# Identity products at 17 waits of TensorE, and a new order in the placing of rows, in a four-layer attention and FFN kernel

## The chip, the cores and the metric

The kernel runs on one core of a Trainium2 chip. The time is device microseconds of one execution. A core has five engines with a queue each: TensorE (PE, with its weight loads shown as PEld), VectorE (DVE), ScalarE (ACT), GpSimd (POOL) and SyncE (SP, which here issues most DMAs). They meet through semaphores. The granted clock of TensorE is shown as a fraction of full speed: 1.00 and 0.50 are its two levels, 2.4 and 1.2 GHz.

## The reference

The input is x of 8 x 256 rows of 256 values, 2048 rows in all, and a context of 192 values a row. Eight blocks follow, each x = x + block(layernorm(x)): a cosine attention and an FFN of 18 experts (layer 0), a cross attention with 16 heads and a ternary gated FFN (layer 1), a cross attention with 8 heads and a routed FFN (layer 2), and a ternary attention with an up and a down product, f1 and f2, and a routed FFN (layer 3). The last one is

```python
    logits = xf @ Wr + br                      # 2048 x 8
    topk_logits, topk_idx = jax.lax.top_k(logits, 2)
    gates = jax.nn.softmax(topk_logits, axis=1)
    dense_gates = zeros((T, E)).at[arange(T)[:, None], topk_idx].set(gates)
    h = relu(einsum('td,edh->teh', xf, W1) + b1)   # 8 experts, hidden 1024
    y = einsum('teh,eho->teo', h, W2) + b2
    out = einsum('te,teo->to', dense_gates, y)
```

## The kernel before

X, 16 tiles of 128 rows, stays in SBUF from the first stage to the last. The stages run one behind the other: l0_cosine, l0_ffn, l1_xattn, l1_ffn, l2_xattn, l2_ffn, text_side, place_and_route, routed_tiles. The order of each engine's work is written out by hand in the stage's block, and a barrier of all engines stands between two stages, so no engine starts the next stage before all have left the last. Most stages go through four chunks of 512 rows (c = 0 to 3, NC = 4, TPC = 4 tiles in a chunk).

What begins a stage is much the same everywhere. The coefficients of layernorm are worked out on DVE and ACT (L174 to L186), rows are normalised on DVE, ACT or POOL (in l1_xattn and l2_xattn by L1297), turned by TensorE (products with the identity: L1083, L1537, L1756), copied out of PSUM and in the attentions split into a high and a low part (L1301 on DVE, L1414 on POOL for the context); only then comes the first large product (L1094, L1543, L1765). In l2_ffn the products L1773 of a chunk wait for ACT L1844, which copies the results of L1765; turn_last (L1812) turns the rows normalised for the next stage. In text_side three maxima over all rows are found (largest: L2115, L2117), and each sets a scale; the products f1 (L2190) follow the second one.

place_and_route does the down product of layer 3's attention and routes the rows. For a chunk c: scale(c) writes the integers qh from the hidden values (ACT L2413, two halves of 128x2048), down(c) multiplies them (PE L2449, 32 products), add(c) adds to X and takes the statistics (DVE L2507), root and normalise give rows (ACT L2417, L2423), turn(c) turns them (PE L2458), copy_turned copies (ACT L2430), logits(c) multiplies by the router's weights (PE L2467), choose(c) finds the two best experts (DVE L2535 to L2539), count(c) counts the rows before each row (PE L2476 to L2482), place(c) makes slots of the counts (DVE L2548 to L2554), and POOL sends the chunk's rows to their slots in HBM by eight indirect DMAs (L2603), 32 in all. qh has two buffers, so scale(2) waits for down(0), scale(3) for down(1). Ahead of that POOL adds a row to all of X (lifts, L2597), after DVE's shift (L2577). SP loads the second weights of two experts after each scale(c) (L2396, 1 MB each, into the memory that held the hidden values), after down(3) the first weights of the last two experts (L2399, 1 MB each), and stores X in four parts of 512 KB (L2403). tables() works out which tile of slots belongs to which expert. routed_tiles then loads 39 tiles of slots, and for each multiplies by W1 and W2 of its expert (PE L2691, L2703).

## Time and profile before

| | us |
|---|---|
| median of 3 runs | 1616.82 (1614.81 to 1618.86) |
| the profiled execution | 1626.62 |
| its span, first to last instruction | 1624.8 |
| PE busy | 1419.4 (87%) |
| DVE, ACT, POOL busy | 971.6, 792.2, 615.8 |
| mean granted clock of TensorE in it | 0.940 |

The profiled execution is 0.6% longer than the median of the runs. PE is busy for most of the span in every stage but around the stages' starts and in place_and_route (1241.6 to 1327.4 us), where its digits in the 40 slices are low. An engine's busy time is not its worth: an idle PE costs time only where the work behind it waits for it. The granted clock fell to 0.50 fourteen times.

### The profile page before, as it was taken

To read this page: it belongs to the slowest core of one execution; us is meant where nothing else is said; L and a number is where in the kernel's file an instruction comes from. 1 tells how busy PE (TensorE), PEld (TensorE's weight loads), DVE (VectorE), ACT (ScalarE), POOL (GpSimd) and SP (SyncE) were. 2 spreads that over 40 slices of the span, in tenths; PEclk is the share of its full clock that TensorE was granted. 3 is DMA by queue.
4 is the path that set the end of the run, shared out by engine and by line. 5 is a ranking of instruction groups with operands and counts; after the bars stand their busy time and mean duration, and the time that the engine had idled before them with its cause. 6 is when DMAs were issued, how large, how long until landed. Compare 5 with 4: busy or idle time off the path is not lost. (4 is left out here: it accounts for less than half of the span.)

```text
span 1624.8 us, 28154 instructions
## 1 busy us (share of the span) xinstructions
PE 1419.4 (87%) x9234; PEld 1130.7 (70%) x9255; DVE 971.6 (60%) x2369; ACT 792.2 (49%) x1923; POOL 615.8 (38%) x812
## 2 busy tenths in 40 slices
PE   6689999599999999958699999788787539999998
PEld 4478888477777777735477766456554429999997
DVE  4768888955555656548856665455586424444443
ACT  2643444465555555528666565342657414334342
POOL 0238999463344443330254544001522431212222
PEclk9799999799999999989899999999898659999999
DMA  8000213219400000010000000100603721222220
GB/s 289 20 21 19 65 54 124 95 59 312 135 2 1 2 1 1 1 39 1 17 1 1 1 1 27 52 1 0 254 1 102 264 98 31 38 38 36 36 37 8
DMA packets 69261, 92.89 MB, mean 57 GB/s; under 512 B 7160, under 2 KB 60416, under 8 KB 68224
## 3 DMA queue, kind: packets, MB, share of 16 engines
q1 hardware_dynamic: 61968, 82.55, 16.2%
q0 software_dynamic: 7152, 8.55, 3.0%
q8 instruction: 78, 1.28, 0.3%
q14 instruction: 63, 0.52, 0.1%
HBM read 56.35 MB, written 35.63 MB: 57 GB/s over the span
## 5 line engine op out<-in xcount | busy, mean ns | idle before, releaser
L1422 POOL TENSOR_SCALAR XT<-XT,l1x_rs 128x256 f32<-128x256 f32 x256 | 118.4, 482 | 189.7 <-DVE l1x_rs L1306 189.7
L1310 DVE TENSOR_REDUCE l1x_nmax<-bank 128x2 f32<-128x512 f32 x128 | 87.5, 685 | 108.9 <-PE bank L1132 108.9
L1249 ACT ACTIVATE XT<-bank,l1x_nmax 128x256 f32<-128x256 f32 x256 | 118.9, 472 | 68.4 <-DVE l1x_nmax L1310 68.4
L2668 POOL DMA_INDIRECT out_x<-XT x39 | 60.7, 1558 | 237.1 <-DVE XT L2763 229.1
L2691 PEld LDWEIGHTS bank<-XT,l3x_qw 128*128 128x128 f32 x1248 | 147.2, 194 | 3.5 <-issue 0.9
L2691 PE MATMUL bank<-XT,l3x_qw 128*128 128x128 f32 x1248 | 147.7, 277 | 1.0 <-issue 0.5
L2703 PE MATMUL bank<-l3x_wd,CT 128*128 x624 | 141.0, 379 | 0.0
L1144 PE MATMUL bank<-ident,XT 128*128 128x128 f32 x768 | 120.8, 280 | 7.5 <-DVE l2x_pt L1317 3.5
L2703 PEld LDWEIGHTS bank<-l3x_wd,CT 128*128 128x128 f32 x624 | 115.6, 190 | 14.1
L855 DVE SCALAR_TENSOR_TENSOR X<-bank,l0f_gates,X 128x256 f32<-128x256 f32 x288 | 118.9, 474 | 2.6 <-PE bank L776 2.5
L1144 PEld LDWEIGHTS bank<-ident,XT 128*128 128x128 f32 x768 | 84.3, 140 | 41.2 <-POOL XT L1422 20.9
L2738 ACT ACTIVATE CT<-bank,l3x_b 128x128 f32<-128x128 f32 x156 | 44.6, 368 | 126.8 <-PE bank L2691 126.8
L1317 DVE COPY l1x_pt<-bank 128x512 f32<-128x512 f32 x128 | 87.9, 687 | 30.5 <-PE bank L1144 30.5
L810 ACT ACTIVATE l0f_h<-bank 128x512 f32<-128x512 f32 x72 | 43.1, 599 | 127.6 <-PE bank L760 126.0
L2782 DVE TENSOR_SCALAR CT<-bank,l3x_b 128x128 f32<-128x128 f32 x156 | 44.1, 344 | 90.4 <-PE bank L2691 90.2
L774 PE MATMUL bank<-l0f_wdhi,l0f_hhi 128*128 128x256 f32 x288 | 82.9, 288 | 10.1 <-DVE l0f_hlo L846 10.0
L846 DVE TENSOR_TENSOR l0f_hlo<-l0f_h,l0f_hhi 128x512 fp32r<-128x512 f32 x72 | 68.6, 953 | 32.6 <-ACT l0f_hhi L814 32.3
L1422 POOL TENSOR_SCALAR XT<-XT,l2x_rs 128x256 f32<-128x256 f32 x128 | 59.1, 481 | 72.5 <-DVE l2x_rs L1306 72.0
L776 PE MATMUL bank<-l0f_wdhi,l0f_hlo 128*128 128x256 f32 x288 | 81.8, 284 | 0.0
L775 PE MATMUL bank<-l0f_wdlo,l0f_hhi 128*128 128x256 f32 x288 | 81.7, 284 | 0.0
L1310 DVE TENSOR_REDUCE l2x_nmax<-bank 128x2 f32<-128x512 f32 x64 | 43.5, 683 | 60.3 <-PE bank L1132 60.3
L1249 ACT ACTIVATE XT<-bank,l2x_nmax 128x256 f32<-128x256 f32 x128 | 59.4, 472 | 30.0 <-DVE l2x_nmax L1310 29.8
(529 smaller groups left out, 3770.3 us busy)
## 6 DMA issues: line engine op xcount, KB each, us to landing
slots<-blank SPq DMA_DIRECT2D x9, 1987.5 KB, 21.4
l3x_wu<-in_L_ffn_W SPq DMA_DIRECT2D x8, 1024.0 KB
l3x_wd<-in_L_ffn_W SPq DMA_DIRECT2D x8, 1024.0 KB
XT<-slots SPq DMA_DIRECT2D x39, 132.5 KB, 2.1
l0f_wu<-in_L_ffn_upT SPq DMA_DIRECT2D x18, 128.0 KB, 2.1
l0f_wd<-in_L_ffn_downT SPq DMA_DIRECT2D x18, 128.0 KB, 2.3
X<-in_x SPq DMA_DIRECT2D x4, 512.0 KB, 5.6
l0x_later<-in_L_xattn_W_f1T SPq DMA_DIRECT2D x1, 2048.0 KB
```

Of the source, the lines that this page charges most:

```text
L774: pe.matmul(y, h_hi[:, c % 2, w], wd_r[s][0][:], start=True, stop=False)
L775: pe.matmul(y, h_hi[:, c % 2, w], wd_r[s][1][:], start=False, stop=False)
L776: last = pe.matmul(y, h_lo[:, c % 2, w], wd_r[s][0][:], start=False, stop=True)
L846: dve.tensor_tensor(h_lo[:, c % 2, :], h[:, c % 2, :], h_hi[:, c % 2, :].bitcast(F32), ALU.subtract).then_inc(lo_done, 1)
L855: dve.scalar_tensor_tensor(X[:, t, :], YB[c % 2 * 2 + j // 2][:, j % 2 * D:(j % 2 + 1) * D], gates[:, t, e:e + 1], X[:, t, :], ALU.mult, A ...
L1144: last = pe.transpose(tp[:, c:c + P], pr[n % 3][:, i, q, kt * P:(kt + 1) * P], K.ident[:])
L1249: act.activation(pr[n % 3][:, i, q, :], sc[(2 * n + i) % 3][:, q * S:(q + 1) * S], ACT.Exp, bias=nmax[:, n % 3, i, q:q + 1], accum_out=sum ...
L1310: dve.tensor_reduce(nmax[:, n % 3, i, :], sc[(2 * n + i) % 3][:].rearrange("p (q s) -> p q s", q=QT), AX, ALU.max, negate=True).then_inc(m ...
L1317: dve.tensor_copy(pt[n % 2][:, i, :], tp[:]).then_inc(pt_ok, 1)
L1422: pool.tensor_scalar(t, t, rs[:, n % 3, i, q:q + 1], 1.0, ALU.mult, ALU.mult).then_inc(norm_ok, 1)
L2691: last = pe.matmul(up_b[i % 2][half][:, j * P:(j + 1) * P], chosen[i % 2][:, k, m * P:(m + 1) * P], xT[i % 2][:, k, :], start=k == 0, stop ...
L2703: last = pe.matmul(y_b[i % 2][:, 0:D], hT[i % 2][:, m, :], wd[:, ds(e * HT + m, 1), :].rearrange("p a n -> p (a n)"), start=m == 0, stop=m ...
```

## The change

keep_running(pe, K, bank, n) issues n products of the 128x128 bf16 identity with 256 columns (the identity's own bytes read as bf16) into the first 256 columns of a PSUM bank that is written anew afterwards. Nobody reads the result. It is called at the start of six stages, of place_and_route and of routed_tiles, and ahead of or behind waits within them: 616 products in all. In place_and_route the second halves of the first two scalings go to DVE (ahead of shift), ACT does scale(2) ahead of root(0) and scale(3) around copy_turned(0), SP's loads of the second weights wait for the halves by engine (q_act, q_dve in place of q_ok), and its last two weight loads and the four stores wait for the last choice as well (chosen_ok). In turn and count the waits for buffers go ahead of the products.

```diff
+def keep_running(pe, K, bank, n):
+    for _ in range(n):
+        pe.matmul(bank[:, 0:2 * P], K.identb[:], K.ident[:].bitcast(BF16), start=True, stop=True)
...
@@ l0_cosine
                 pe.wait_ge(roots, NC)
+                keep_running(pe, K, bank[0], 28)
                 pe.wait_ge(summed, NW)
@@ l0_ffn
+                    if n == 6:
+                        keep_running(pe, K, bank[3], 24)
                     pe.wait_ge(hi_done, n + 1)
...
+                keep_running(pe, K, bank[4], 26)
                 turn_rows(0)
@@ cross_attention
+                keep_running(pe, K, tp, 60 if H == 16 else 32)
                 for n in steps:
...
                         unit(u)
+                        if u == ("x", 0):
+                            keep_running(pe, K, tp, 44)
@@ l1_ffn
+                keep_running(pe, K, gb[0], 76)
                 turn_rows(0)
@@ l2_ffn
+                    if c == 2:
+                        keep_running(pe, K, bank[4], 22)
                     pe.wait_ge(v_ok, KD * (c + 1))
...
                 def outputs(c, half):
+                    if c == 0 and half == 0:
+                        keep_running(pe, K, bank[1], 14)
...
+                keep_running(pe, K, bank[0], 28)
                 turn_rows(0)
...
                 if K.last >= 6:
+                    keep_running(pe, K, bank[0], 38)
                     turn_last(NC - 1)
@@ text_side
-                def largest(r):
+                def largest(r, ahead=0, between=0):
+                    keep_running(pe, K, tp[1], ahead)
                     pe.wait_ge(peak, r + 1)
                     pe.transpose(kb_t[0:1, 0:P], item[:, r:r + 1], K.ident[:]).then_inc(turned, 1)
+                    keep_running(pe, K, tp[1], between)
                     pe.wait_ge(topped, r + 1)
...
-                largest(0)
+                largest(0, 0, 4)
+                keep_running(pe, K, tp[1], 16)
...
-                largest(1)
+                largest(1, 8, 4)
+                keep_running(pe, K, tp[1], 16)
...
-                largest(2)
+                largest(2, 12, 4)
@@ place_and_route
+    ACT_HALVES, DVE_HALVES = (1, 2, 4, 6), (1, 2, 2, 2)
...
                 for c in range(NC):
-                    sp.wait_ge(q_ok, 2 * (c + 1))
+                    sp.wait_ge(q_act, ACT_HALVES[c])
+                    sp.wait_ge(q_dve, DVE_HALVES[c])
...
                 sp.wait_ge(y_done, 2 * NC)
+                sp.wait_ge(chosen_ok, NC)
                 for e in range(E - 2, E):
...
-                def scale(c):
+                def scale(c, half):
                     if c >= 2:
                         act.wait_ge(y_done, 2 * (c - 1))
...
-                scale(0)
-                scale(1)
+                scale(0, 0)
+                scale(1, 0)
+                scale(2, 0)
+                scale(2, 1)
                 for c in range(NC):
                     root(c)
                     normalise(c)
+                    if c == 0:
+                        scale(3, 0)
                     copy_turned(c)
-                    if c + 2 < NC:
-                        scale(c + 2)
+                    if c == 0:
+                        scale(3, 1)
...
                 def down(c):
-                    pe.wait_ge(q_ok, 2 * (c + 1))
+                    pe.wait_ge(q_act, ACT_HALVES[c])
+                    pe.wait_ge(q_dve, DVE_HALVES[c])
...
                 def turn(c):
+                    pe.wait_ge(xT_ok, KD * c) if c else None
+                    if c != 1:
+                        keep_running(pe, K, turn_b[0], (12, 0, 16, 16)[c])
                     pe.wait_ge(xn_ok, TPC * (c + 1))
-                    pe.wait_ge(xT_ok, KD * c) if c else None
...
                 def count(c):
+                    if c:
+                        pe.wait_ge(pos_ok, c)
+                    if c >= 2:
+                        keep_running(pe, K, count_b, (12, 16)[c - 2])
                     pe.wait_ge(chosen_ok, c + 1)
                     if c:
-                        pe.wait_ge(pos_ok, c)
                         pe.wait_ge(past_ok, c + 1)
...
+                keep_running(pe, K, logit_b, 24)
                 down(0)
                 down(1)
...
+                for c in range(2):
+                    w = slice(KN // 2, KN)
+                    dve.tensor_scalar(qh[c][:, w, :], hid[:, c, w, :], inv, Q_LIFT, ALU.mult, ALU.add).then_inc(q_dve, 1)
                 dve.scalar_tensor_tensor(shift[:], colsum, scale2[1], bias2, ALU.mult, ALU.add).then_inc(shift_ok, 1)
@@ routed_tiles
+                keep_running(pe, K, bank[7], 20)
                 turn_input(0)
```

The order of TensorE's instructions at the start of l1_xattn, before (L1083 turns the first rows, L1094 and L1097 are products of the high and low parts of queries and keys):

```order
L1083 MATMUL bank<-ident,XT 128x128 x4
L1094 MATMUL bank<-l1x_xhi,l1x_wqhi 128x256 x2
L1094 MATMUL bank<-l1x_xlo,l1x_wqhi 128x256 x2
L1094 MATMUL bank<-l1x_xhi,l1x_wqlo 128x256 x2
L1097 MATMUL bank<-l1x_chi,l1x_wkhi 128x256
L1097 MATMUL bank<-l1x_clo,l1x_wkhi 128x256
L1097 MATMUL bank<-l1x_chi,l1x_wklo 128x256
```

And in the changed kernel, where L100 is the product of keep_running:

```order
L100 MATMUL bank<-ident,identb 128x256 x60
L1092 MATMUL bank<-ident,XT 128x128 x4
L100 MATMUL bank<-ident,identb 128x256 x44
L1103 MATMUL bank<-l1x_xhi,l1x_wqhi 128x256 x2
L1103 MATMUL bank<-l1x_xlo,l1x_wqhi 128x256 x2
L1103 MATMUL bank<-l1x_xhi,l1x_wqlo 128x256 x2
L1106 MATMUL bank<-l1x_chi,l1x_wkhi 128x256
L1106 MATMUL bank<-l1x_clo,l1x_wkhi 128x256
```

60 products stand ahead of the first turning and 44 between it and the first product of queries; of the work itself nothing moves.

The order of ScalarE's instructions from the start of place_and_route, before (L2413 scale, L2417 root, L2423 normalise, L2430 copy_turned; semaphores are used again from stage to stage and go by their first name, l2x_ydone is here y_done):

```order
L2413 ACTIVATE l3x_wu<-l3x_wd,l3x_lift,l3x_inv 128x2048 x4
L2417 ACT_TABLE_LOAD
L2417 ACTIVATE l3t_coef<-l3t_coef 128x4 [waits l3t_var]
L2423 ACTIVATE XT<-X,l3t_coef 128x256 [waits l3t_coef]
L2423 ACTIVATE XT<-X,l3t_coef 128x256 x3
L2430 ACTIVATE XT<-bank 128x512 [waits l3t_tdone] x2
L2413 ACTIVATE l3x_wu<-l3x_wd,l3x_lift,l3x_inv 128x2048 [waits l2x_ydone]
L2413 ACTIVATE l3x_wu<-l3x_wd,l3x_lift,l3x_inv 128x2048
L2417 ACTIVATE l3t_coef<-l3t_coef 128x4 [waits l3t_var]
```

And in the changed kernel (L2438 scale, L2442 root, L2448 normalise, L2455 copy_turned; here l2x_xbo is y_done):

```order
L2438 ACTIVATE l3x_wu<-l3x_wd,l3x_lift,l3x_inv 128x2048 x2
L2438 ACTIVATE l3x_wu<-l3x_wd,l3x_lift,l3x_inv 128x2048 [waits l2x_xbo] x2
L2442 ACT_TABLE_LOAD
L2442 ACTIVATE l3t_coef<-l3t_coef 128x4 [waits l3t_var]
L2448 ACTIVATE XT<-X,l3t_coef 128x256 [waits l3t_coef]
L2448 ACTIVATE XT<-X,l3t_coef 128x256 x3
L2438 ACTIVATE l3x_wu<-l3x_wd,l3x_lift,l3x_inv 128x2048 [waits l2x_xbo]
L2455 ACTIVATE XT<-bank 128x512 [waits l3t_tdone] x2
L2438 ACTIVATE l3x_wu<-l3x_wd,l3x_lift,l3x_inv 128x2048 [waits l2x_xbo]
L2442 ACTIVATE l3t_coef<-l3t_coef 128x4 [waits l3t_var]
```

Two halves are gone (DVE does them), scale(2) stands ahead of the load of the table for root(0), and the first half of scale(3) ahead of the copies of chunk 0's turned rows.

The order of SyncE's DMAs in place_and_route, before (l2x_olo is q_ok, l2x_ydone is y_done, l2x_xbo is x_ok):

```order
L2396 DMA l3x_wd<-in_L_ffn_W 128x8x256 [waits l2x_olo]
L2396 DMA l3x_wd<-in_L_ffn_W 128x8x256
L2396 DMA l3x_wd<-in_L_ffn_W 128x8x256 [waits l2x_olo]
L2396 DMA l3x_wd<-in_L_ffn_W 128x8x256
L2396 DMA l3x_wd<-in_L_ffn_W 128x8x256 [waits l2x_olo]
L2396 DMA l3x_wd<-in_L_ffn_W 128x8x256
L2396 DMA l3x_wd<-in_L_ffn_W 128x8x256 [waits l2x_olo]
L2396 DMA l3x_wd<-in_L_ffn_W 128x8x256
L2399 DMA l3x_wu<-in_L_ffn_W 128x2x1024 [waits l2x_ydone]
L2399 DMA l3x_wu<-in_L_ffn_W 128x2x1024
L2403 DMA out_x<-X 128x4x256 [waits l2x_xbo] x4
```

And in the changed kernel (l2x_ydone is q_act, l2x_olo is q_dve, l2x_xbo is y_done, l2x_xadded is x_ok):

```order
L2421 DMA l3x_wd<-in_L_ffn_W 128x8x256 [waits l2x_ydone,l2x_olo]
L2421 DMA l3x_wd<-in_L_ffn_W 128x8x256
L2421 DMA l3x_wd<-in_L_ffn_W 128x8x256 [waits l2x_ydone,l2x_olo]
L2421 DMA l3x_wd<-in_L_ffn_W 128x8x256
L2421 DMA l3x_wd<-in_L_ffn_W 128x8x256 [waits l2x_ydone,l2x_olo]
L2421 DMA l3x_wd<-in_L_ffn_W 128x8x256
L2421 DMA l3x_wd<-in_L_ffn_W 128x8x256 [waits l2x_ydone,l2x_olo]
L2421 DMA l3x_wd<-in_L_ffn_W 128x8x256
L2425 DMA l3x_wu<-in_L_ffn_W 128x2x1024 [waits l3t_chosen,l2x_xbo]
L2425 DMA l3x_wu<-in_L_ffn_W 128x2x1024
L2429 DMA out_x<-X 128x4x256 [waits l2x_xadded] x4
```

The DMAs are the same and in the same order; the last six stand behind a wait for chosen_ok.

## Rows read from the trace of the kernel before

**Rows 1.** Windows: length, PE, PEld, DVE, ACT, POOL busy, PEclk, DMA share, GB/s.

```profile
308.26:328.74 20.48, 5.28 (x24) 4.61 (x23) 18.67 (x30) 8.37 (x10) 13.21 (x9) 0.50 0.02 6
...
799.77:816.84 17.07, 6.39 (x28) 5.80 (x30) 11.83 (x20) 6.01 (x11) 8.21 (x9) 0.50 0.16 40
1035.30:1042.12 6.82, 3.72 (x17) 3.72 (x18) 5.02 (x19) 2.92 (x6) 0.00 (x0) 0.50 0.54 150
...
1205.96:1212.79 6.83, 5.42 (x13) 2.10 (x15) 6.44 (x12) 2.04 (x3) 2.51 (x17) 0.50 0.00 1
...
sum 187.74, PE 88.79 PEld 67.33 DVE 104.39 ACT 69.93 POOL 93.08; mean PE 6.34 PEld 4.81 DVE 7.46 ACT 5.00 POOL 6.65
```

**Rows 2.** Timeline of POOL, scatters: start, duration, instruction, idle before and its releaser.

```profile
1272.02 1.24 POOL L2603 DMA_INDIRECT slots<-XT,l3t_slot  x1 [20.56 <-DVE l3t_slot L2554]
...
1285.57 0.96 POOL L2603 DMA_INDIRECT slots<-XT,l3t_slot  x1 [3.43 <-DVE l3t_slot L2554]
...
1312.74 0.96 POOL L2603 DMA_INDIRECT slots<-CT,l3t_slot  x1 [7.13 <-DVE l3t_slot L2554]
...
1321.61 0.96 POOL L2603 DMA_INDIRECT slots<-CT,l3t_slot  x1 [0.31 <-issue]
```

**Rows 3.** Timeline of PE, ACT, SP and DVE, place_and_route.

```profile
1245.71 9.40 PE L2449 MATMUL bank<-l3x_qw,l3x_wu 128*128 128x256 bf16 x64 [5.06 <-ACT l3x_wu L2413]
...
1270.94 4.08 ACT L2413 ACTIVATE l3x_wu<-l3x_wd,l3x_lift,l3x_inv 128x2048 bf16<-128x2048 f32 x2
...
1283.63 0.88 SPq L2399 DMA_DIRECT2D l3x_wu<-in_L_ffn_W  x2
...
1308.39 0.19 DVE L2535 TENSOR_TENSOR l3t_vals<-bank,l3x_br 128x32 f32<-128x32 f32 x1 [13.39 <-remote]
```

**Rows 4.** Windows of line L2449 alone: length, PE, PEld, clock, DMA share, GB/s.

```profile
1250.33:1254.90 4.57, 4.57 (x44) 4.01 (x41) 1.00 1.09 352
1275.07:1281.05 5.98, 5.98 (x29) 4.24 (x30) 0.50 0.81 227
```

**Rows 5.** Timeline, start of l1_xattn.

```profile
313.50 1.28 ACT L186 ACT_TABLE_LOAD   x1 [8.66 <-PEq L94]
...
325.23 0.77 PE L1094 MATMUL bank<-l1x_xhi,l1x_wqhi 128*128 128x256 f32 x2 [6.38 <-POOL l1x_chi L1414]
```

**Rows 6.** Timeline, start of l2_xattn.

```profile
800.20 1.28 ACT L186 ACT_TABLE_LOAD   x1 [2.90 <-PEq L94]
...
805.68 1.12 PE L1083 MATMUL bank<-ident,XT 128*128 128x128 f32 x4 [7.28 <-DVE XT L1297]
811.57 0.77 PE L1094 MATMUL bank<-l2x_xhi,l2x_wqhi 128*128 128x256 f32 x2 [4.77 <-DVE l2x_xlo L1301]
```

**Rows 7.** Timeline, start of l1_ffn.

```profile
712.15 1.28 ACT L186 ACT_TABLE_LOAD   x1 [5.45 <-PEq L94]
...
720.47 1.12 PE L1537 MATMUL bank<-ident,l1f_xq 128*128 128x128 f32 x4 [11.30 <-POOL l1f_xq L1520]
...
724.80 3.19 PE L1543 MATMUL bank<-l1f_q,l1f_xq_t 128*128 128x512 bf16 x7 [1.25 <-ACT l1f_xq_t L1597]
```

**Rows 8.** Timeline of PE, l2_ffn.

```profile
1038.40 3.68 PE L1756 MATMUL bank<-ident,l2f_xn 128*128 128x128 f32 x16 [5.94 <-DVE l2f_xn L1919]
...
1046.37 3.85 PE L1773 MATMUL bank<-l2f_w,l2f_vT 128*128 128x328 f32 x13 [0.78 <-ACT l2f_vT L1844]
...
1068.71 6.37 PE L1773 MATMUL bank<-l2f_w,l2f_vT 128*128 128x328 f32 x16 [3.58 <-ACT l2f_vT L1844]
...
1138.38 1.97 PE L1812 MATMUL bank<-ident,l2f_xn 128*128 128x128 f32 x8 [5.02 <-POOL l2f_xn L1905]
```

**Rows 9.** Timeline of PE, text_side, start of the f1 products.

```profile
1207.37 0.63 PE L2190 MATMUL bank<-l3x_wu,l3x_qw 128*128 128x512 bf16 x1 [2.55 <-POOL l3s_avgq L2106]
```

**Rows 10.** Timeline of PE, start of routed_tiles.

```profile
1331.75 5.67 PE L2691 MATMUL bank<-XT,l3x_qw 128*128 128x128 f32 x32 [0.52 <-issue]
```

**Rows 11.** Groups of DVE in text_side: busy, mean ns, idle before.

```profile
L2256 DVE TENSOR_SCALAR l3x_wu<-XT 128x1024 bf16<-128x1024 f32 x4 | 2.8, 708 | 0.1
```

More of the change, by code:

```diff
@@ L2382, in place_and_route @@
         mean2, dif, var, std, rstd, nmr = (coef[:, i, :] for i in range(6))
-        q_ok, y_done, x_ok, shift_ok, lifted = (K.sem("l3t_" + n) for n in ("q", "ydone", "x", "shift", "lifted"))
+        q_act, q_dve, y_done, x_ok, shift_ok, lifted = (K.sem("l3t_" + n) for n in ("qact", "qdve", "ydone", "x", "shift", "lifted"))
         var_ok, std_ok, coef_ok, xn_ok, t_done, xT_ok = (K.sem("l3t_" + n) for n in ("var", "std", "coef", "xn", "tdone", "xt"))
@@ L2407, in _ @@
             def _(act):
-                def scale(c):
+                def scale(c, half):
                     if c >= 2:
                         act.wait_ge(y_done, 2 * (c - 1))
-                    for half in range(2):
-                        w = slice(half * KN // 2, (half + 1) * KN // 2)
-                        act.activation(qh[c % 2][:, w, :], hid[:, c, w, :], ACT.Identity, bias=const["lift"], scale=inv).then_inc(q_ok, 1)
+                    w = slice(half * KN // 2, (half + 1) * KN // 2)
+                    act.activation(qh[c % 2][:, w, :], hid[:, c, w, :], ACT.Identity, bias=const["lift"], scale=inv).then_inc(q_act, 1)
                 def root(c):
```

## The prediction, made before the changed kernel was run

> **What bounds the kernel.** I read the windows first, stage by stage, for the granted clock and PE's busy time. TensorE's clock fell to 0.50 in fourteen stretches, 187.7 us in all, in which PE was busy for only 88.8 us [rows 1]. That is the whole prize of the clock: 88.8 us of work at half speed is 44.4 us of extra duration. Most of it can't be won. In the stretch from 308.26 to 328.74, for one, DVE was busy for 18.67 of 20.48 us, POOL for 13.21 and PE for 5.28 [rows 1]: there a faster PE mostly waits more, and so it is in l0_ffn and l1_ffn. What counts is the cold work at places where PE itself is what the rest waits for.
>
> The second thing is place_and_route. There the timeline of POOL is the one to read: its 32 scatters come every 1.27 us (from 1312.74 to 1321.61 are seven of these steps), 32 x 1.27 = 40.5 us; they begin at 1272.02 and the last ends at 1322.57, 50.6 us later [rows 2]. The 10 us between are two waits for slots: 3.43 us ahead of chunk 1 and 7.13 ahead of chunk 3 (the chunks are 0 to 3). The stage ends with POOL, whatever PE's clock is. The second wait is a late signal: DVE's choice for chunk 3 began at 1308.39 after 13.39 us of idle, released by something that the trace only calls remote, while the last weights and the stores were moved and the scatters ran (2 MB each, issued from 1283.63 on). The first one has a plain cause: ACT scaled chunk 3 only behind the copies of chunk 1's turned rows, from 1270.94 to 1275.02, and down(3) began then; chunk 1's counting and slots come behind that [rows 3].
>
> **What a product costs.** Products of the same shape (L2449, bf16, 256 columns) take 4.57 / 44 = 0.104 us each at 1.00 and 5.98 / 29 = 0.206 at 0.50 [rows 4]. So 616 are 64 us hot or 127 us cold; almost all of them stand in waits.
>
> **Starts of stages.** A product can't begin ahead of the barrier. In l1_xattn it opens at 313.50, and until the first product of queries at 325.23 60 products, the turning and 44 products have to fit. After PE began to work steadily at 325.23 the clock rose at 328.74, 3.5 us later [rows 1, 5]; in l2_xattn from 811.57 to 816.84, 5.3 us [rows 1, 6]. I take 5.3: 26 products cold (5.3 us) and 34 hot (3.5) end at 322.3, the turning (1.12 us cold in l2_xattn, 0.6 hot) at about 322.9. The first product of queries followed the turning's end by 4.8 us in l2_xattn, where DVE splits x (805.68 + 1.12 to 811.57) [rows 6], and the 44 products need 4.6, so PE goes on at 327.7, hot. Before, it went on at 325.23 with 3.5 us cold, as much work as from 327.0 hot. **l1_xattn: -0.7** (a gain is positive here), between -2 and +1.2 (if the clock rises after 3.5 us). In l2_xattn the block starts at 800.20; 26 cold and 6 hot end at 806.1, the turning at 806.7, as before (806.8); the 44 end at 811.3, ahead of DVE's split at 811.57. The cold stretch of 5.3 us is halved, 2.6 at best [rows 6]. **l2_xattn: +2.0** (1 to 2.6).
>
> In l1_ffn 76 products from 712.15 take 5.3 + 50 x 0.104 = 10.5 and end at 722.65, 2.2 us after the first turning of before (720.47). Hot turnings (1.12 before, two of them ahead of the gate products) give 1.1 back; the seven gate products (3.19 us cold) at the ratio of the two prices of rows 4 give 1.6 [rows 7]. **l1_ffn: +0.5** (-0.5 to 1.5), since what follows is bound by DVE and ACT. l0_cosine and l0_ffn: **+0.5** (0 to 1.5), hidden behind POOL and DVE; the cover is large, and if it weren't there the 24 products ahead of expert 6 would cost 2.5.
>
> In l2_ffn the clock was low for L1773 of chunk 2: 16 products in 6.37 us, hot 0.29 each (13 in 3.85), 4.7. The 22 products take 2.3 of the 3.58 us of idle ahead of them, and 1.3 remains. **+1.5** (0 to 1.7) [rows 8]. The start with 28: nothing (-1 to 1), since the clock rose of itself within the turnings. outputs(0, 0) with 14: nothing, they stand beside ACT's copies. turn_last(3): 38 hot products are 4.0 us against 5.02 us of idle for POOL; what follows is a stage in which ACT is the slower one. I take **-0.6** for this and the three maxima's short rows of 4 (-1.8 to 0.6) [rows 8].
>
> I count nothing at places without products: the rows don't show what would keep the clock up there.
>
> In text_side the f1 products start at 1207.37 after 2.55 us of idle and run cold to 1212.79, 5.42 us [rows 1, 9]. largest(1) puts 28 products there; 16 behind it are 1.7 us, within the idle. Hot, the 5.4 us are 2.7. **+2.6** (2.0 to 2.7). routed_tiles: the first 32 products took 5.67 us cold, of which 2.8 at most are the clock's, but the 20 products are 4.1 us cold and may not raise it alone: **+1.1** (-1 to +2) [rows 10]. Sum of the products outside the placing: 0.5 - 0.7 + 2.0 + 0.5 + 1.5 - 0.6 + 2.6 + 1.1 = **6.9 us**.
>
> **Placing.** ACT's scaling of a half takes 2.04 [rows 3]; DVE does halves now. DVE's nearest row is 128x1024 in 0.71, so 1.42 for 2048 (0.7 to 3) and 2.8 for the two, ahead of shift, behind which POOL's lifts wait and behind them add(0) [rows 11]. Chunk 0 is whole at about 1243.6 in place of 1245.71, and the lift of chunk 0 comes about 2.8 us later, at 1247.3, about when the first product's results are there: these two cancel to 0 to 2 us gained. The 24 products ahead of down(0) take 2.5 to 5.0 of the 5.06 us of idle there [rows 3]; at the upper end they eat the gain of the scaling. down(2), ahead of chunk 0's counting, is 32 products and gives 3.3 if it is hot throughout [rows 4]. So the first slots are 0 to 5.3 us earlier; I take 2. scale(3) ahead of copy_turned(1) takes the first wait away: 3.43 - 0.30. Stores and weights behind the last choice take the traffic away from the choices: 7.13 - 0.30. Chunk 3's slots are wanted 24 x 1.27 = 30.4 us after the first scatter; before they came 40.7 after it, 13.4 of which was the late signal. Then POOL sends without a gap: 10.0 + 2 = **12 us** (8 to 16). What is late next is POOL itself. The 4 MB that moved take some 12 us at 350 GB/s [rows 4], from about 1294 to 1306, before POOL's end at about 1311; they lie on the placing of chunk 3 and on the tables, which have that slack. On SP all six DMAs stand behind one wait, and nothing behind them but the stage's end. If they slipped past it, each microsecond would count.
>
> **Sum.** 6.9 + 12 = 18.9 us. The profiled execution (1626.62) becomes 1607.7, and the median of the runs, 0.6% lower, 1616.82 - 18.9 = 1597.9, that is **1598**. A comparison of this kernel can tell about 0.3%, 4.9 us, from nothing.
>
> **Rivals.** (1) The products give nothing: what they win at a start is lost by those that stand ahead of the turning. For it: l1_xattn is already negative, l1_ffn near nothing. Against: l2_xattn and f1 have a wait that holds them all. Then 1616.8 - 12 = 1605. (2) The placing gains nothing: the late signal comes with the scatters themselves, whose queue goes on, and the choices stay late. Then 1616.8 - 6.9 = 1610. (3) Slower: the clock does not rise by these products, and each costs 0.206 ahead of the work. l1_xattn: 60 end at 325.9, the turning at 327.0, the 44 at 336.1, +10.9; l1_ffn 76 end at 727.8, +7.3; l2_xattn 5.4; chunk 2 of l2_ffn 22 x 0.206 - 3.58 = 1.0; turn_last 2.8; f1 0.8: 28.2, less 12 from the placing, 1633. It decides from 17 us on, about 0.6 of that overshoot. Against it: products of this very shape ran at 1.00 at 1250.33 [rows 4]; and in l2_ffn 16 turnings, themselves products with the identity, were all that PE had done from 1038.40 until the clock rose at 1042.12 [rows 1, 8]. The Trainium skill (the same page, section "Part 4: PE-mode transpose") says that a transpose doesn't count for the clock as work does; if products with an identity were treated so, this rival would be the outcome, but the trace disagrees for the turnings themselves.
>
> **Chances and range.** Forecast 0.74, rival 1 0.12, rival 2 0.08, rival 3 0.04, others 0.02. All low ends: -2 + 1 - 0.5 + 0 - 1 - 1.8 + 2 - 1 + 8 = 4.7 us, 1612; all high ends, 1.2 + 2.6 + 1.5 + 1.5 + 1.7 + 1 + 0.6 + 2.7 + 2 + 16 = 30.8, 1586, hardly all at once: I take 1588 to 1612, which holds rivals 1 and 2. Faster 0.92 (the forecast, rival 1 and most of rival 2), same 0.04, slower 0.04.
>
> **What would show it.** POOL's scatters in place_and_route without an idle over 1 us, ending about 39 to 41 us after the first; the granted clock 1.00 at the first product of queries in l2_xattn and at f1; L1094 of l1_xattn beginning near 327.7 less what came before; L1773 of chunk 2 in 4.7 us; the last scatter's end followed by routed_tiles within 6 us, as before. Wrong would be a fall of the clock while products run, a wait for slots ahead of chunk 3, or the start of routed_tiles waiting for the stores.

## The result and the profile after

The changed kernel took 1608.94 us (median of 6 runs, 1604.35 to 1617.45), the kernel before 1616.84 in the same comparison: a ratio of 0.9951, 95% interval 0.9933 to 0.9969, a gain of 7.9 us. A second comparison gave 0.9943 (0.9921 to 0.9964). The forecast was 1598, a gain of 18.9. The direction was right, the size was not. Three executions in the comparisons of e5 to e10 below (of e10 4178.62 us, of e8 2449.61, of the kernel before 2848.27) are slow ones and left out of the ratios.

The page of the kernel after, its span, its line on PE, and the granted clock in 40 slices:

```profile
span 1612.3 us, 29411 instructions
...
PE 1477.3 (92%) x9871; PEld 1178.9 (73%) x9871; DVE 975.7 (61%) x2371; ACT 787.1 (49%) x1921; POOL 615.8 (38%) x812
...
PEclk9999999899999999999999999999899859999999
```

The profiled execution lasted 1614.07 us, 12.6 less than the profiled one of before (1626.62). That is more than the medians say, and this difference is the first thing to explain. The fourteen stretches at 0.50 became ten ahead of the last tile; three of them, by windows of the same kind as [rows 1], are these:

```profile
309.25:319.49 10.24, 6.14 (x31) 4.65 (x30) 8.83 (x26) 4.31 (x6) 4.09 (x5) 0.50 0.06 14
...
800.77:804.19 3.42, 2.83 (x14) 2.01 (x15) 2.37 (x10) 2.86 (x5) 2.71 (x4) 0.50 0.15 43
1097.73:1104.56 6.83, 6.83 (x21) 4.98 (x21) 2.32 (x13) 0.20 (x1) 2.16 (x4) 0.50 0.00 0
```

All stretches ahead of the last tile sum to 92.2 us, with PE busy for 58.9, in place of 187.7 and 88.8 [rows 1]. The stretch of 20.48 us at the start of l1_xattn is 10.24 us now, with PE busy on identity products in it, and 17.07 us at the start of l2_xattn became 3.42. The stretch at f1 is gone. One of 6.83 us in l2_ffn stayed, where there are no products (at 1097.73).

The starts of the stages, by the timeline of PE (start, duration, instruction, idle before). They answer to [rows 5 to 7] and [rows 9]:

```profile
315.20 8.79 PE L100 MATMUL bank<-ident,identb 128*128 128x256 bf16 x60 [4.10 <-PEq L94]
323.83 0.60 PE L1092 MATMUL bank<-ident,XT 128*128 128x128 f32 x4
...
328.99 0.49 PE L1103 MATMUL bank<-l1x_xhi,l1x_wqhi 128*128 128x256 f32 x2
...
724.36 0.60 PE L1549 MATMUL bank<-ident,l1f_xq 128*128 128x128 f32 x4
...
727.33 1.89 PE L1555 MATMUL bank<-l1f_q,l1f_xq_t 128*128 128x512 bf16 x8 [0.87 <-ACT l1f_xq_t L1610]
...
801.36 5.02 PE L100 MATMUL bank<-ident,identb 128*128 128x256 bf16 x32 [1.84 <-PEq L94]
...
812.48 0.48 PE L1103 MATMUL bank<-l2x_xhi,l2x_wqhi 128*128 128x256 f32 x2 [0.87 <-DVE l2x_xlo L1313]
...
1205.70 0.59 PE L2213 MATMUL bank<-l3x_wu,l3x_qw 128*128 128x512 bf16 x2 [0.32 <-POOL l3s_avgq L2125]
```

In l1_xattn the first product of queries (L1103) starts 13.8 us after the stage's start (315.16), in place of 11.7 [rows 5], but hot. In l2_xattn it starts 0.87 us behind the last product, hot. In l1_ffn eight gate products (L1555) take 1.89 us, where seven took 3.19 [rows 7]; L1549 behind the 76 products is the turning. The 76 did not hold the clock from their first one on: they began at 714.40 behind 3.02 us of idle, and the clock was at 0.50 from 715.44 to 718.85.

The scatters of place_and_route, which answer to [rows 2]: 32 with no gap.

```profile
1268.32 1.24 POOL L2642 DMA_INDIRECT slots<-XT,l3t_slot  x1 [18.79 <-DVE l3t_slot L2590]
...
1278.73 0.96 POOL L2642 DMA_INDIRECT slots<-XT,l3t_slot  x1 [0.30 <-issue]
...
1297.70 0.96 POOL L2642 DMA_INDIRECT slots<-CT,l3t_slot  x1 [0.30 <-issue]
...
1307.81 0.96 POOL L2642 DMA_INDIRECT slots<-CT,l3t_slot  x1 [0.30 <-issue]
```

This is as forecast: no wait for slots, and the last ends 40.5 us after the first. The stage lasts 76.6 us (1237.24 to 1313.85) in place of 85.9. And yet most of this was not gained, as the first experiment shows.

### The profile page after: what moved, and what is told of

Its sections match the earlier page's. It is cut to its first block and busy times, and to the rows that moved or that the text cites. A ratio compares the mean times of both kernels' runs of the same rounds, so it can differ in the third digit from the quotient of the medians.

```text
span 1612.3 us, 29411 instructions
## 1 busy us (share of the span) xinstructions
PE 1477.3 (92%) x9871; PEld 1178.9 (73%) x9871; DVE 975.7 (61%) x2371; ACT 787.1 (49%) x1921; POOL 615.8 (38%) x812
## 5 line engine op out<-in xcount | busy, mean ns | idle before, releaser
L1261 ACT ACTIVATE XT<-bank,l1x_nmax 128x256 f32<-128x256 f32 x256 | 118.9, 472 | 68.5 <-DVE l1x_nmax L1322 68.4
L100 PE MATMUL bank<-ident,identb 128*128 128x256 bf16 x616 | 84.0, 301 | 36.9 <-PEq L2413 22.9
L1329 DVE COPY l1x_pt<-bank 128x512 f32<-128x512 f32 x128 | 87.8, 686 | 30.5 <-PE bank L1153 30.5
L100 PEld LDWEIGHTS bank<-ident,identb 128*128 128x128 bf16 x616 | 65.3, 108 | 51.6 <-issue 38.8
```

What stands on the lines that cost most here:

```text
L100: pe.matmul(bank[:, 0:2 * P], K.identb[:], K.ident[:].bitcast(BF16), start=True, stop=True)
L1261: act.activation(pr[n % 3][:, i, q, :], sc[(2 * n + i) % 3][:, q * S:(q + 1) * S], ACT.Exp, bias=nmax[:, n % 3, i, q:q + 1], accum_out=sum ...
L1329: dve.tensor_copy(pt[n % 2][:, i, :], tp[:]).then_inc(pt_ok, 1)
```

## The experiments

The stages below are read from one profile for each kernel: start to start, in us. l0_cosine varied between 63.6 and 68.9 whatever the kernel, so it is left out. That isn't the products' doing: e4 and e10 have the same instructions there, and e4 was 5.2 us behind at 32.5 us, long ahead of the stage's 28 products (60.53 in e4, 55.29 in e10); eight turnings (L432) took 1.97 us in e4 and 1.10 in e10. The column l0f-text is the sum of the six stages between.

| kernel | l0f-text | of it l2_ffn | first scatter after | last scatter's end after | placing | routed |
|---|---|---|---|---|---|---|
| before | 1173.2 | 107.6 | 30.4 | 81.0 | 85.9 | 297.4 |
| e1 before again | 1173.2 | 107.6 | 30.5 | 72.5 | 77.2 | 298.4 |
| e11 before, third | 1173.6 | 107.6 | 30.5 | 72.5 | 77.2 | 298.3 |
| e5 bulk last | 1173.7 | 108.2 | 29.8 | 70.6 | 77.3 | 298.1 |
| e3 no products | 1173.2 | 108.2 | 30.0 | 70.8 | 76.1 | 297.0 |
| after | 1168.4 | 105.9 | 31.1 | 71.5 | 76.6 | 298.4 |
| e2 after again | 1169.3 | 106.0 | 31.2 | 71.6 | 76.4 | 295.6 |
| e4 products only | 1163.2 | 102.9 | 27.2 | 68.9 | 73.6 | 296.0 |
| e14 the same again | 1165.7 | 104.3 | 27.5 | 68.0 | 72.7 | 296.6 |
| e10 products outside only | 1164.9 | 102.8 | 31.3 | 71.9 | 76.6 | 296.7 |
| e8 lifts held | 1165.3 | 102.8 | 28.6 | 69.1 | 75.2 | 295.8 |
| e9 shift first | 1165.9 | 104.3 | 30.2 | 70.8 | 75.7 | 296.6 |
| e12 scale around copy | 1165.9 | 104.3 | 27.8 | 68.5 | 73.2 | 296.5 |
| e13 from layer 2 | 1168.5 | 106.1 | 28.5 | 69.0 | 73.7 | 298.6 |

A single stage must be read with care. e5 differs from the kernel before by one wait in the placing, and yet its l0_ffn took 246.2 us in place of 245.1 and its text_side 97.4 in place of 99.0, both ahead of the edit; e3 took 246.1 and 97.4, and the three profiles of before agree to 0.1 us in both stages. What makes this difference stays open.

**The kernel before, profiled again** (e1, e11; no edit).

> The kernel before, unchanged, for a second profile. Theory A (my 13.4 us late signal in place_and_route belonged to the one profiled execution, which was 9.8 us over the median): in this profile the choice of chunk 3 on DVE waits for under 5 us, POOL's wait for slots ahead of chunk 3 is under 3 us in place of 7.13, and the span is 1612 to 1618. Rival B (the late signal comes in every execution with the bulk traffic): the wait ahead of chunk 3 is again about 7 us and place_and_route lasts about 86 us. Ratio to before 1.000 in both.

> The kernel before, a third profile. Theory A: place_and_route 76.5 to 78 us, the wait for slots ahead of chunk 3 under 1 us. If the stage is about 86 us again, the late signal is common after all and the comparisons of the medians must be explained in another way.

Measured: e1 1617.55 us, ratio 1.000 (0.9986 to 1.0014); e11 1614.80 in its one execution. In both, place_and_route took 77.15 us. The timeline of POOL in e1, ahead of chunk 1, at chunk 3 and at the end, and DVE's longest waits in the stage (engine, line, releaser: us in total, times, longest):

```profile
1271.47 1.24 POOL L2603 DMA_INDIRECT slots<-XT,l3t_slot  x1 [20.58 <-DVE l3t_slot L2554]
...
1283.17 0.96 POOL L2603 DMA_INDIRECT slots<-XT,l3t_slot  x1 [1.59 <-DVE l3t_slot L2554]
...
1303.45 1.17 POOL L2603 DMA_INDIRECT slots<-CT,l3t_slot  x1 [0.30 <-issue]
...
1312.53 0.96 POOL L2603 DMA_INDIRECT slots<-CT,l3t_slot  x1 [0.30 <-issue]
```

```profile
DVE X L2507 <- PE bank L2449: 8.7, 2, 7.3
...
DVE l3t_vals L2535 <- PE bank L2467: 4.3, 1, 4.3
```

Ahead of chunk 3 there is no wait in e1 (1303.45 is its first scatter), and the choice of chunk 3 waits 4.3 us for PE's product and for nothing remote. The late signal of 13.39 us on which the 7.13 us of my sum rested [rows 2, 3] was in one of three profiled executions of the same program, and that one, 1626.62 us, was slower than all it was compared with (1618.86 at most). Even the wait ahead of chunk 1 was 1.59 us here, not 3.43. Theory A stands: of the 9.3 us between the stages of the two first profiles, 8.7 are the odd execution. The late signal did not come again in thirteen more profiles, seven of them with the bulk at its old place ahead of the last choice.

The trace of the odd execution shows more than one late signal. The two lines of it that lead to the choice of chunk 3 [rows 3], and the choice in e1:

```profile
1299.10 0.60 ACT L2430 ACTIVATE CT<-bank 128x512 f32<-128x512 f32 x1 [3.61 <-remote]
1299.75 3.58 PE L2467 MATMUL bank<-l3x_wr,CT 128*128 128x8 f32 x16 [5.73 <-issue]
```

```profile
1296.00 0.19 DVE L2535 TENSOR_TENSOR l3t_vals<-bank,l3x_br 128x32 f32<-128x32 f32 x1 [4.31 <-PE bank L2467]
```

The turning that ACT copies had ended at 1294.03, 5.1 us ahead of the second copy, and DVE's choice began 5.06 us after the product's end (1303.33 to 1308.39); in e1 it began 0.1 us after it. Ahead of chunk 1, DVE made the slots 2.0 us after the counting's end (1281.82 to 1283.80). The traffic alone does not make signals late: in the four us from 1295 on the DMA engines moved 391 GB/s in the odd execution and 389 in e1. What did stays open.

**The changed kernel, profiled again** (e2; no edit).

> The changed kernel, unchanged, for a second profile and more runs. Both theories: ratio 0.993 to 0.997. place_and_route again 76 to 77 us with no gap over 1 us between scatters; if that stage varies here by more than 2 us, theory A says nothing.

Measured 1609.05 us, 0.9943 (0.9921 to 0.9964). The placing took 76.4 us, as it did at first.

**No products** (e3).

```diff
 def keep_running(pe, K, bank, n):
-    for _ in range(n):
+    for _ in range(0):
```

> The changed kernel with the 616 products left out (the order of the placing as changed). Theory A: the placing is worth 3 to 6 us of the 7.9, so this runs in 0.996 to 0.999 of before and is 3 to 5 us slower than the changed kernel. Rival B: the placing is worth 9 us and the products nothing: 0.994 to 0.996, equal to the changed kernel.

**Products only** (e4, and again as e14): scaling, its semaphores and SP's waits as before, all products kept.

```diff
-                sp.wait_ge(chosen_ok, NC)
...
-                scale(0, 0)
-                scale(1, 0)
-                scale(2, 0)
-                scale(2, 1)
+                scale(0)
+                scale(1)
...
-                    if c == 0:
-                        scale(3, 0)
                     copy_turned(c)
-                    if c == 0:
-                        scale(3, 1)
+                    if c + 2 < NC:
+                        scale(c + 2)
...
-                for c in range(2):
-                    w = slice(KN // 2, KN)
-                    dve.tensor_scalar(qh[c][:, w, :], hid[:, c, w, :], inv, Q_LIFT, ALU.mult, ALU.add).then_inc(q_dve, 1)
```

> The kernel before with all 616 products and the waits of turn and count ahead of them, the scaling and SP's order as before. Theory A (products worth 3 us, placing 5): 0.997 to 0.999. Rival B: 1.000 to 1.002. By my prediction's sum the products were worth 6.9 us outside the placing: 0.9957.

> e4 again, in the same call as the two above. Ratio 0.992 to 0.995; place_and_route 73.2 to 74 us, l2_ffn 102.8 or 105.9 us by where the clock falls.

Measured: e3 1616.97 us, 0.9993 (0.9979 to 1.0008): without its products the change is worth nothing that can be told. e4 1605.73 us, 0.9930 (0.9906 to 0.9953), and e14 1605.85, 0.9921 (0.9902 to 0.9941): the products alone are worth 11 to 13 us by the ratios and are, by the medians, 3.2 us faster than the whole change. The intervals overlap with e2's, so that the medians alone don't show this last difference. Both theories of e3 and e4 had put too much on the placing. The trace names the place: in e4 the first scatter comes 27.2 us after the stage's start, in the changed kernel 31.1.

**Bulk last alone** (e5).

```diff
                 sp.wait_ge(y_done, 2 * NC)
+                sp.wait_ge(chosen_ok, NC)
```

> The kernel before with one edit: the last two weight loads and the four stores wait for the last choice. By my prediction this alone takes away the wait ahead of chunk 3: 6 to 7 us, 0.996. Theory A (that wait is not there in most executions, the second profile of before had a stage of 77.2 us with one gap of 1.59): 0.999 to 1.001, stage 76.5 to 77.2 us, first scatter 30.4 us after the stage's start.

Measured 1618.82 us, 1.0017 (0.9998 to 1.0035), stage 77.3. My term of 6.8 us is refuted by itself. The last scatter ends 1.9 us earlier than in e1: the first one comes 0.6 us earlier, and the wait of 1.59 us ahead of chunk 1 was not there (0.30), though ACT's order is the old one. But the stage's end stands 6.7 us behind it in place of 4.7: POOL's rows now share the DMA engines with the bulk until the end. That the bulk is the cause was not tried by itself. The windows of the changed kernel show the overlap, length, busy of PE, PEld, DVE, ACT, POOL, clock, DMA share and GB/s, around its last scatter at 1307.81:

```profile
1292.00:1296.00 4.00, 0.00 (x0) 0.00 (x0) 3.51 (x17) 0.00 (x0) 3.09 (x4) 0.50 0.83 311
...
1304.00:1308.00 4.00, 0.00 (x0) 0.00 (x0) 0.00 (x0) 0.00 (x0) 3.06 (x4) 0.50 1.09 377
1308.00:1312.00 4.00, 0.00 (x0) 0.00 (x0) 0.00 (x0) 0.00 (x0) 0.78 (x1) 0.50 0.24 73
```

**Lifts held, and shift first** (e8, e9), both on the changed kernel.

```diff
                 for c in range(NC):
+                    if c == 2:
+                        pool.wait_ge(var_ok, 2)
                     xt = X[:, c * TPC:(c + 1) * TPC, :]
```

```diff
+                dve.scalar_tensor_tensor(shift[:], colsum, scale2[1], bias2, ALU.mult, ALU.add).then_inc(shift_ok, 1)
                 for c in range(2):
...
-                dve.scalar_tensor_tensor(shift[:], colsum, scale2[1], bias2, ALU.mult, ALU.add).then_inc(shift_ok, 1)
```

> The changed kernel, POOL's lifts of chunks 2 and 3 held until the second variance. Theory C: in the changed kernel DVE's small 128x4 sums of the first variance stand still until a lift on POOL ends (1.45 and 2.31 us in place of 0.17), which makes the first normalising 3.4 us late, leaves PE idle for 4.5 us and lets the clock fall. Then here they take 0.17 each, the first scatter comes 26 to 28 us after the stage's start in place of 31.1, and the stage lasts 72 to 74 us in place of 76.5. Rival D: the first scatter is late because the scaling on ACT (scale(2) ahead of root(0)) is in the way: then first scatter stays at 30 to 31 us.

> The changed kernel, DVE issues shift ahead of its two halves of the scaling, so the lifts start 2.5 us earlier. Theory C: the lifts end about 10 us after the stage's start; the small sums that begin at 8.6 wait for the last lift only, 1.3 us in place of 3.4, first scatter about 29 us, or 27 if the clock then holds; stage 73 to 75 us. Rival D: no change, 31 and 76.5.

The timelines of POOL, DVE, PE and ACT in the changed kernel, at the first variance:

```profile
1240.22 9.30 POOL L2636 TENSOR_TENSOR X<-X,l3t_shift 128x1024 f32<-128x1024 f32 x4 [28.47 <-DVE l3t_shift L2616]
...
1245.79 1.45 DVE L2555 TENSOR_TENSOR l3t_coef<-stats 128x4 f32<-128x4 f32 x1
...
1247.24 2.31 DVE L2557 TENSOR_TENSOR l3t_coef<-stats 128x4 f32<-128x4 f32 x1
...
1252.82 1.97 PE L2490 MATMUL bank<-ident,XT 128*128 128x128 f32 x8 [4.48 <-ACT XT L2448]
```

L2555 and L2557 are sums of 128x4 values with both operands in SBUF, and took 1.45 and 2.31 us. POOL's four lifts run from 1240.22 to 1249.52, 2.33 each; the first sum ends at 1247.24, when the third lift ends, the second at 1249.55, when the last does. (L2556 between them, a difference of the same kind, ran in 0.15 us at 1247.16, where one lift ends and the next begins.) PE then waits 4.48 us for the rows, and the clock is low from 1251.33 to 1264.99. The same lines with the lifts of chunks 2 and 3 held (e8):

```profile
1236.93 4.67 POOL L2638 TENSOR_TENSOR X<-X,l3t_shift 128x1024 f32<-128x1024 f32 x2 [28.47 <-DVE l3t_shift L2616]
...
1242.50 0.17 DVE L2555 TENSOR_TENSOR l3t_coef<-stats 128x4 f32<-128x4 f32 x1
...
1242.66 0.16 DVE L2557 TENSOR_TENSOR l3t_coef<-stats 128x4 f32<-128x4 f32 x1
...
1245.91 0.18 DVE L2564 RECIPROCAL l3t_coef<-l3t_coef 128x4 f32<-128x4 f32 x1 [2.62 <-ACT l3t_coef L2442]
...
1248.45 1.97 PE L2490 MATMUL bank<-ident,XT 128*128 128x128 f32 x8 [3.41 <-ACT XT L2448]
```

Both sums take 0.17 us. What is late next is ACT: root(0) stands behind scale(2) and a table load, and DVE waits 2.62 us for it. So theory C is right about the sums, and rival D is right too, for what was hidden behind them. The first scatter comes at 28.6 and the stage takes 75.2 us, both later than theory C had them (26 to 28, and 72 to 74), and the time is 1605.17 us, 0.9930 (0.9906 to 0.9954). Of 3.9 us between 31.1 and e4's 27.2, holding the lifts gives back 2.5: root(0) comes 1.1 us earlier (11.7 us after the stage's start, 12.8 in the changed kernel), and down(2) takes 5.01 us in place of 6.46, since the low stretch ends earlier. ACT's order and the clock are left for the other 1.4; no run parts these two.

In e9 the halves run beside the lifts, and each waits for the other. DVE's two halves (L2615, L2616) and POOL's four lifts, in the changed kernel, then in e9:

```profile
1237.26 2.48 DVE L2615 TENSOR_SCALAR l3x_wu<-l3x_wd,l3x_inv 128x2048 bf16<-128x2048 f32 x2 [0.31 <-PEq L2068]
```

```profile
1234.62 4.58 DVE L2616 TENSOR_SCALAR l3x_wu<-l3x_wd,l3x_inv 128x2048 bf16<-128x2048 f32 x2
...
1234.79 11.27 POOL L2636 TENSOR_TENSOR X<-X,l3t_shift 128x1024 f32<-128x1024 f32 x4 [26.09 <-DVE l3t_shift L2613]
```

The halves take 4.58 us in place of 2.48 and the lifts 11.27 in place of 9.30, so the sums collide as before (1.02 and 2.31 us). Measured 1607.48 us, 0.9945 (0.9921 to 0.9968): theory C's 29 or 27 us for the first scatter did not come, 30.2 did.

**Products outside place_and_route only** (e10), without those in down, turn and count.

```diff
-                    if c != 1:
-                        keep_running(pe, K, turn_b[0], (12, 0, 16, 16)[c])
...
-                    if c >= 2:
-                        keep_running(pe, K, count_b, (12, 16)[c - 2])
...
-                keep_running(pe, K, logit_b, 24)
```

> The 520 products outside place_and_route alone, that stage's work as before (no products in it, SP and the scaling as before). Theory A: the products outside are worth about 6 us and those in the placing 3 to 4 (the stage lasted 73.6 us with them and 77.2 without): 0.995 to 0.998, stage 77 us. Rival: all the gain of the products is outside: 0.993, as with all of them.

Measured 1606.75 us, 0.9943 (0.9919 to 0.9967), stage 76.6. The medians can't part it from e4. The traces can: the first scatter goes from 31.3 us to 27.2 with the 96 products of the stage, and the stage from 76.6 to 73.6 or 72.7 (e14). The first two down products and the first turning, in e10 and then in e4:

```profile
1232.65 10.05 PE L2472 MATMUL bank<-l3x_qw,l3x_wu 128*128 128x256 bf16 x64 [5.05 <-ACT l3x_wu L2436]
...
1245.06 1.66 PE L2481 MATMUL bank<-ident,XT 128*128 128x128 f32 x8 [2.36 <-ACT XT L2446]
```

```profile
1236.21 3.67 PE L2472 MATMUL bank<-l3x_qw,l3x_wu 128*128 128x256 bf16 x32 [1.33 <-ACT l3x_wu L2436]
1240.19 3.67 PE L2472 MATMUL bank<-l3x_qw,l3x_wu 128*128 128x256 bf16 x32 [0.31 <-ACT l3x_wu L2436]
...
1245.73 1.09 PE L2483 MATMUL bank<-ident,XT 128*128 128x128 f32 x8 [0.57 <-ACT XT L2446]
```

Most of it is down(0) and down(1): the 64 products took 10.05 us in e10, where the clock fell 3.3 us after the stage's start, and 3.67 and 3.67 in e4. So the first turning begins 13.7 us after the stage's start in place of 16.5, and runs hot too.

**Scale around copy** (e12), e4 with the halves of a later chunk put on both sides of the copies.

```diff
+                    if c + 2 < NC:
+                        scale(c + 2, (0,))
                     copy_turned(c)
                     if c + 2 < NC:
-                        scale(c + 2)
+                        scale(c + 2, (1,))
```

> e4 (all products, all scaling on ACT, SP's order as before) with one edit: the first half of scale(c + 2) ahead of copy_turned(c), the second behind it. Theory: down(2) and down(3) start 0.8 to 2 us earlier, the wait for slots ahead of chunk 1 (1.52 us) shrinks to under 1, the stage lasts 72 to 73.3 us in place of 73.6; the time 0.991 to 0.994. Rival: the copies are 1 to 2 us later and the logits with them, stage 74 to 75.

Measured 1605.99 us, 0.9917 (0.9895 to 0.9940), stage 73.2 and no gap between scatters. But e14, which lacks the edit, had no gap either and 72.7 us, so nothing can be told for it. (e14's 72.7 us and its l2_ffn of 104.3 lie outside what was written down for it.) By the medians e8, e4, e14 and e12 are the fastest versions, 1605.17 to 1605.99, all 3 to 4 us under the changed kernel's; their intervals overlap with one another and with its own.

**From layer 2 on** (e13), e4 without its 258 products in l0_cosine, l0_ffn, l1_xattn and l1_ffn.

```diff
-                keep_running(pe, K, tp, 60 if H == 16 else 32)
+                keep_running(pe, K, tp, 0 if H == 16 else 32)
...
-                keep_running(pe, K, gb[0], 76)
```

> e4 without its 258 products in l0_cosine, l0_ffn, l1_xattn and l1_ffn. My prediction's terms there sum to 0.3 us (0.5 - 0.7 + 0.5), so equal to e4 within 1 us, with l1_ffn 1.4 us longer (88.3 in place of 86.9) and l1_xattn and l0_ffn 0 to 1 us shorter. Rival: the products at the start of layer 1 carry much of the gain: 3 us or more slower than e4, 0.995 or over.

Measured 1609.28 us, 0.9941 (0.9922 to 0.9961); l1_ffn 88.3 us, l0_ffn 244.8, l1_xattn 399.3. The stages of layers 0 and 1 are together no slower than in e4 (732.5 and 732.3), as my terms said; the whole is 3.4 us slower than e14 by the medians, which is the rival's "3 us or more" without its ratio of 0.995, and the intervals of e13 and e14 overlap. In the profiles the 3.4 us are in l2_ffn (106.1 against 102.9 and 104.3), routed_tiles (298.6 against 296.0 and 296.6) and text_side, where both kernels issue the same instructions.

## Why the prediction was right and wrong

**The products outside the placing: right in sum, in part by luck.** The five profiles without products against the eight with all of those outside, means of each stage: l0_ffn -0.6, l1_xattn -0.1, l1_ffn +1.3, l2_xattn +1.9, l2_ffn +3.7, text_side +1.1, routed_tiles +1.3, in sum 8.6 us, for 6.9 forecast; the changed kernel's own two profiles alone give 5.4. Term by term:

- l2_xattn (2.0 forecast) came as worked out, and l1_xattn (-0.7) nearly: the 60 products took 8.79 us (8.8 forecast), though the clock rose 4.3 us after their start and not 5.3. (The upper end of that term, +1.2, doesn't follow from its condition: 17 cold products in place of 26 make it about 0.)
- f1, 2.6: it ran hot from its first product and took 27.8 us in place of 30.3. But the 16 products behind the first maximum ran cold for 3.60 us, and the next work (L2145) began 5.3 us after the stage's start, where it began after 4.0 before and 3.6 in e3. And e3 and e5, without products, had a text_side of 97.4 us, where the eight have 97.3 on average: against those two the stage gained nothing.
- L1773 of chunk 2 in l2_ffn, 1.5, "in 4.7 us": 6.0 us. Behind the first eight products it now waits 1.06 us for DVE. From the stage's start to the next line it won 1.0 us, 0.6 of it at the start.
- l2_ffn as a whole, 3.7 for 0.9: it varied between 102.8 and 106.1 with the same code, as the clock did or did not fall 64 us into it, in a place without products, for which I had counted nothing. The changed kernel's own two profiles had the fall.
- routed_tiles, 1.1: the mean is right, the single profiles are not. Its first 32 products took 5.59 us in the changed kernel's first profile, cold as before (5.67), and 3.81 in the second (e2).

So text_side and chunk 2 fell short, the rest of l2_ffn and l1_ffn went over, and these cancel.

**Placing, "10.0 + 2 = 12 us (8 to 16)": wrong, and by its size the whole of the error (11.3 of 11.0 us).** This is the step that failed: a wait of one odd execution was priced as part of every one. Against the two ordinary profiles of before the placing was worth 0.7 us (77.2 to 76.5). Term by term: (1) 7.13 - 0.30 for the late signal: nothing, it belonged to one execution. I had the warning in hand: the profiled execution was 9.8 us over the median of the runs, I noted it as 0.6%, scaled it away, and took the one 13.39 us wait marked remote as part of every execution. (2) 3.43 - 0.30 for chunk 1: 1.3 at most, the same error; and that the new order of ACT took it away isn't shown, since e5, e10 and e14 have the old order and no wait there either. (3) The first slots 2 us earlier: 0.6 us later, since DVE's halves pushed the lifts back 2.4 us and the lifts then held DVE's sums of the variance. I had seen the lifts come 2.8 us later and had asked only whether add(0) would wait for them, not what the later lifts run beside. (4) The bulk behind the last choice: not free at the end, 0.1 to 0.4 us in the changed kernel, 0.7 in e3 and 2.0 in e5.

**The rivals.** The time fell on rival 2 (1610, given 0.08), "the placing gains nothing", but not for its reason: the signals weren't late through the scatters, they were not late at all. Rival 3, products that stay cold, is refuted: the stretches at the starts shortened. (The page of the Trainium skill that it calls "the same page" is "TensorE: Matmul & The Clock Gate".) With (1) to (3) at their measured values (0 + 1.3 - 0.6) the sum is 6.9 + 0.7 = 7.6, where 7.9 was measured; that it comes so near is luck, given the spread of the stages. The range of 1588 to 1612 held the time.

**The signs I had named.** No gap over 1 us between scatters, 40.5 us in all: came. Clock 1.00 at l2_xattn's first product and at f1: came. The first product of queries in l1_xattn: 13.8 us after the stage's start, for 14.2. The last scatter's end followed by routed_tiles within 6 us: 5.1 and 4.7. L1773 of chunk 2 in 4.7 us: did not come. And one sign of being wrong came, the clock falling while products run, at 715.44, with no harm to the stage (86.9 us, 88.1 before). The signs of the placing were right and the size was wrong, because they compare with a profile and not with the ordinary execution.

## What to carry to other kernels

When the profiled execution is slower than the median by more than the runs differ among themselves, find the wait that it has too much before building a term on any wait; a second profile of the kernel before is the cheapest experiment there is. Cheap identity products ahead of a wait on TensorE are worth it where PE's first work after the wait is what the rest waits for, and cost next to nothing where they end before the wait does; at the cold price they can end behind it (as at the first maximum, where the next work began 1.3 us later than before). Moving work to DVE is not free when GpSimd works on large tensors at the same time: ask which small DVE instruction with two SBUF operands, on the path, will now run beside it. In e4 these sums began 0.2 us after the last lift's end, and took 0.17.

## What the runs showed of the hardware

A DVE sum of two SBUF operands of 128x4 values, 0.16 us by itself, took up to 2.31 us, until the running GpSimd tensor_tensor of 2.33 us had ended (after, e3 and e9, against e8); in the changed kernel's profile one more of the kind (L2556), which began just where a lift ended, took 0.15. DVE's adds with one operand in PSUM were hardly held: 1.84 us for four beside the lifts, 1.66 without. DVE's scaling of two 128x2048 halves and four GpSimd lifts took 2.48 and 9.30 us apart and 4.58 and 11.27 together. The Trainium skill ("SBUF — State Buffer", section "Who interferes with whom") says that the only contention between engines is over the port pair that DVE and GpSimd share, and that it is an exclusive lock; this case's traces agree, with the 2.31 us.

The same program has executions that differ by 4 to 10 us: l0_cosine took 63.6 to 68.9 us, and a stretch at the low clock 64 us into l2_ffn came in some profiles and not in others, worth 3.1 us (105.9 against 102.8). The intervals of the ratios here are 0.14 to 0.24% to either side, which can't part versions 3 us apart; a stage's duration by trace can, where the stage repeats from profile to profile.
